# New orders and PSUM banks for the engines of a two-block adaLN kernel, expert results added straight into the output, padding transfers behind the table

**Profile.** How to read it: one execution, slowest core, us unless ns; L and a number is a source line. 1 busy time by engine, 2 the same in 40 slices (tenths; PEclk the granted TensorE clock), 3 DMA queues, 4 the chain that set the end, 5 groups by cost and what they waited for, 6 DMA issues and landing times. The chain is left out here.

```text
span 1851.3 us, 38699 instructions
## 1 busy us (share of the span) xinstructions
PE 1484.3 (80%) x11601; PEld 1174.7 (63%) x11601; DVE 1319.1 (71%) x2888; ACT 759.7 (41%) x1627; POOL 786.8 (43%) x1324
## 2 busy tenths in 40 slices
PE   3457777789898989898888888898888989882784
PEld 2235454577676767676676767676767767672773
DVE  5667768697978787887779686878878874541442
ACT  1332634545453544535253535445353625240220
POOL 1000142445454546353545444463535453636432
PEclk7667878899999999989798988999999988796887
DMA  6231313364646363636355553636363737552775
GB/s 191 77 119 62 109 64 97 130 205 150 208 149 209 122 209 105 209 134 189 134 167 180 155 186 118 216 105 202 132 201 126 223 127 210 176 170 89 246 229 166
DMA packets 205216, 291.44 MB, mean 157 GB/s; under 512 B 35840, under 2 KB 167936, under 8 KB 200864
## 3 DMA queue, kind: packets, MB, share of 16 engines
q1 hardware_dynamic: 172176, 251.01, 40.4%
q0 software_dynamic: 25824, 27.74, 7.2%
q10 hardware_dynamic: 7088, 11.29, 1.7%
HBM read 215.26 MB, written 70.91 MB: 155 GB/s over the span
## 5 line engine op out<-in xcount | busy, mean ns | idle before, releaser
L944 POOL DMA_INDIRECT acc<-ys,blk x134 | 225.6, 1684 | 443.5 <-issue 220.0
L1822 PE MATMUL bank<-xs_hi,wring 128*128 128x256 f32 x804 | 280.2, 348 | 71.8 <-DVE xs_lo L1509 54.5
L1462 DVE TENSOR_REDUCE mneg<-bank 128x2 f32<-128x512 f32 (+1 forms) x384 | 236.4, 684 | 37.1 <-PE bank L1705 32.2
L1824 PE MATMUL bank<-xs_lo,wring 128*128 128x256 f32 x804 | 241.3, 300 | 1.4 <-issue 1.4
L1823 PE MATMUL bank<-xs_hi,wring 128*128 128x256 f32 x804 | 241.7, 301 | 0.4 <-issue 0.4
L1822 PEld LDWEIGHTS bank<-xs_hi,wring 128*128 128x128 f32 x804 | 167.3, 208 | 114.5 <-DVE xs_lo L1509 49.4
L1838 PE MATMUL y_ps<-wring,h 128*128 128x128 f32 (+1 forms) x1608 | 235.1, 289 | 5.2 <-DVE h L1530 5.2
L1838 PEld LDWEIGHTS y_ps<-wring,h 128*128 128x128 f32 (+1 forms) x1608 | 206.5, 196 | 30.4 <-issue 11.6
L1131 ACT ACTIVATE arena<-bank 128x512 f32<-128x512 f32 x384 | 197.8, 607 | 50.3 <-PE bank L1705 39.3
L807 POOL TENSOR_TENSOR rstd_a<-ve_a,mhalf 128x4 f32<-128x4 f32 x48 | 54.7, 1139 | 328.5 <-DVE ve_a L1341 324.9
L1179 ACT ACTIVATE tt<-bank 128x512 f32<-128x512 f32 x201 | 120.0, 597 | 165.3 <-PE bank L1824 105.8
(11 more groups left out here) (253 smaller groups left out, 3003.2 us busy)
## 6 DMA issues: line engine op xcount, KB each, us to landing
wring<-w_all SPq DMA_DIRECT2D x201, 640.0 KB
blk<-queue SPq DMA_DIRECT2D x67, 272.0 KB
q_stack<-q_rows SPq DMA_DIRECT2D x16, 1024.0 KB
k_stack<-k_rows SPq DMA_DIRECT2D x16, 1024.0 KB
rows<-mod_rows SPq DMA_DIRECT2D x32, 384.0 KB, 5.4
q_rows<-qk_halves SPq DMA_DIRECT2D x48, 256.0 KB
k_rows<-qk_halves SPq DMA_DIRECT2D x48, 256.0 KB
w_all<-wring ACTq DMA_DIRECT2D x4, 1536.0 KB, 6.8
```

The lines of the kernel that those rows point to most:

```text
L944: send(g.indirect_dma_start(acc, bass.IndirectOffsetOnAxis(ap=blk[:, b, t, IDCOL:IDCOL + 1].bitcast(I32), axis=0), ys[:, b % 2, t, :], Non ...
L1462: frees(v.tensor_reduce(dst, ps.bank(use)[:].rearrange("p (h k) -> p h k", k=P if name[0] == "A" else S), AX, ALU.max, negate=True), use)
L1822: mm(dst[:, at], w_hi[:, w], xs_hi[:, b % 2, :], start=True, stop=False)
L1824: last = mm(dst[:, at], w_hi[:, w], xs_lo[:, b % 2, :], start=False, stop=True)
```

**Starting point.**

- measured time, median of 3: 1836.85 us (1833.61 to 1837.3)
- the profiled execution's own time: 1853.13 us
- its span: 1851.3 us
- TensorE busy: 1484.3 us, 80%
- TensorE weight loads: 1174.7 us, 63%
- VectorE busy: 1319.1 us, 71%
- ScalarE busy: 759.7 us, 41%
- Pool busy: 786.8 us, 43%
- mean granted TensorE clock: 0.877
- DMA: 291.44 MB, 157 GB/s on average

**Task.**

```python
x = L0_attn_X                                    # (32, 256, 128)
mod = (_silu(L0_c) @ L0_wmod).reshape(L0_c.shape[0], 6, 1, -1)
sa, ca, ga, sb, cb, gb = (mod[:, i] for ...)      # ga, gb kept at least 0.25 from zero
...
h = _layernorm(x, axis=-1) * (1 + ca) + sa
x = x + ga * _L0_attn_ref(h, ...)                 # one head, softmax over 256 keys
h = _layernorm(x, axis=-1) * (1 + cb) + sb
x = x + gb * _L0_ffn_ref(h, ...)                  # silu(gate) * up, down; blockwise FP4 of x, h and weights
...                                               # mod again, from L1_c and L1_wmod
h = _layernorm(x, axis=-1) * (1 + ca) + sa
x = x + ga * _L1_attn_ref(h, ...)                 # 16 causal heads over the reshaped sequence
h = _layernorm(x, axis=-1) * (1 + cb) + sb
x = x + gb * _L1_ffn_ref(h, ...)
return x

def _L1_ffn_ref(x, gate_w, w1, w2, w3):
    ...
    logits = xf @ gate_w.T                        # experts 4 to 7 are masked: 4 are left
    weights = jax.nn.softmax(logits, axis=-1)
    top_w, top_idx = jax.lax.top_k(weights, 2)
    top_w = top_w / jnp.sum(top_w, axis=-1, keepdims=True)
    cw = jnp.zeros((T, E)).at[jnp.arange(T)[:, None], top_idx].add(top_w)
    h = jax.nn.silu(jnp.einsum('td,edh->teh', xf, w1)) * jnp.einsum('td,edh->teh', xf, w3)
    y = jnp.einsum('teh,ehd->ted', h, w2)
    return jnp.einsum('te,ted->td', cw, y)
```

**Modification.** Four of the five order lists and the list of bank uses are written anew: the same pieces in another sequence, on the same seven banks, with the round cut at another place. The Pool's list stays. `acc` becomes a view of the output, and the copy at the end falls away; for padding rows, whose row numbers lie behind the output, the bounds check now leaves them out in place of adding them to spare rows. The eight transfers that fill the queue up with padding (`flush`) stand behind the table that follows the last scatter and no longer ahead of it. The diff is cut to the orders of SyncE and TensorE and the rest in full; those of ScalarE and VectorE and the bank list are changed in the same manner.

```diff
-USES = [(1, "W3", "A", 4, 2, 29), (0, "eg1", "D", 3, 0, 3), (1, "OT2", "D", 5, 1, 1), (1, "OT3", "D", 4, 1, 2),
...
+USES = [(1, "AT", "A", 4, 2, 30), (0, "eu1", "D", 5, 0, 4), (0, "eu2", "D", 6, 0, 6), (3, "U2", "D", 2, 3, 7),
...
 def sp_order(do):
 
     do(4, "load1"), do(0, "read"), do(0, "weights", 0), do(0, "blocks", 0), do(0, "weights", 1), do(0, "weights", 2)
-    do(0, "weights", 3), do(0, "weights", 4), do(2, "store_q"), do(0, "blocks", 1), do(0, "blocks", 2), do(2, "store_k")
-    do(1, "turn_att"), do(0, "weights", 5), do(2, "stack"), do(0, "weights", 6), do(2, "stack_v"), do(0, "weights", 7)
-    do(0, "weights", 8), do(0, "blocks", 3), do(0, "weights", 9), do(0, "weights", 10), do(1, "store3"), do(2, "load4")
-    do(2, "stack_max"), do(2, "load3"), do(0, "weights", 11), do(4, "load2")
+    do(0, "weights", 3), do(2, "store_q"), do(0, "weights", 4), do(0, "blocks", 1), do(2, "store_k"), do(1, "turn_att")
+    do(0, "weights", 5), do(0, "blocks", 2), do(2, "stack"), do(0, "weights", 6), do(0, "weights", 7), do(1, "store3")
+    do(0, "blocks", 3), do(0, "weights", 8), do(2, "stack_v"), do(0, "weights", 9), do(0, "weights", 10), do(2, "load3")
+    do(0, "weights", 11), do(2, "stack_max"), do(2, "load4"), do(4, "load2")
...
 def pe_order(do):
 
-    do(1, "weigh", 3), do(0, "gate", 1), do(1, "turn_out", 2), do(1, "turn_out", 3), do(0, "up", 0), do(0, "gate", 2)
-    do(1, "turn_att"), do(0, "up", 1), do(3, "gate0", 2), do(0, "up", 2), do(0, "down", 0), do(3, "gate0", 3), do(3, "up0", 2)
-    do(0, "down", 1), do(0, "down", 2), do(0, "lift", 1), do(3, "up0", 3), do(0, "lift", 2), do(4, "turn1"), do(0, "gate", 3)
-    do(4, "value0"), do(2, "value1"), do(0, "gate", 4), do(0, "up", 3), do(4, "key0"), do(0, "up", 4), do(0, "up", 5)
-    do(0, "gate", 5), do(1, "turn4"), do(0, "down", 3), do(1, "logits"), do(4, "query0"), do(0, "down", 4), do(2, "maxima", 0)
-    do(0, "gate", 6), do(3, "turn_h", 0), do(0, "up", 6), do(2, "maxima", 1), do(1, "ranks_in"), do(0, "down", 5)
-    do(3, "turn_h", 1), do(2, "maxima", 2), do(3, "turn_h", 2), do(4, "scores0", 0), do(2, "maxima", 3), do(4, "scores0", 1)
-    do(2, "maxima", 4), do(3, "turn_h", 3), do(2, "maxima", 5), do(0, "gate", 7), do(0, "lift", 3), do(3, "down0")
-    do(2, "turn_max"), do(0, "gate", 8), do(0, "up", 7), do(0, "up", 8), do(4, "probs0", 0), do(4, "probs0", 1)
-    do(0, "gate", 9), do(0, "down", 6), do(0, "gate", 10), do(0, "up", 9), do(4, "out0"), do(3, "turn3"), do(2, "rows", 0)
-    do(0, "down", 7), do(2, "rows", 1), do(0, "down", 8), do(0, "gate", 11), do(2, "rows", 2), do(0, "up", 10), do(0, "down", 9)
-    do(0, "up", 11), do(2, "weigh", 0), do(2, "rows", 3), do(2, "weigh", 1), do(2, "rows", 4), do(0, "down", 10)
-    do(2, "rows", 5), do(0, "down", 11), do(3, "key1"), do(3, "query1"), do(2, "turn_out", 0), do(4, "turn2"), do(1, "lift", 0)
-    do(2, "turn_out", 1), do(2, "weigh", 2), do(4, "gate0", 0), do(1, "gate", 0), do(4, "gate0", 1), do(4, "up0", 0)
-    do(4, "up0", 1)
+    do(1, "turn_att"), do(0, "up", 1), do(0, "up", 2), do(0, "down", 0), do(3, "up0", 2), do(3, "up0", 3), do(0, "lift", 1)
+    do(3, "gate0", 3), do(0, "down", 1), do(0, "down", 2), do(4, "turn1"), do(2, "value1"), do(4, "value0"), do(0, "gate", 3)
+    do(0, "gate", 4), do(0, "up", 3), do(4, "key0"), do(0, "up", 4), do(0, "gate", 5), do(0, "lift", 2), do(4, "query0")
+    do(0, "down", 3), do(1, "turn4"), do(4, "scores0", 0), do(0, "up", 5), do(1, "logits"), do(2, "maxima", 0)
+    do(3, "turn_h", 0), do(3, "turn_h", 1), do(0, "down", 4), do(2, "maxima", 1), do(0, "gate", 6), do(0, "down", 5)
+    do(2, "maxima", 2), do(1, "ranks_in"), do(0, "up", 6), do(2, "maxima", 3), do(3, "turn_h", 2), do(2, "maxima", 4)
+    do(3, "turn_h", 3), do(4, "scores0", 1), do(2, "maxima", 5), do(3, "down0"), do(0, "lift", 3), do(2, "turn_max")
+    do(0, "gate", 7), do(0, "up", 7), do(0, "gate", 8), do(4, "probs0", 0), do(4, "probs0", 1), do(0, "up", 8), do(0, "gate", 9)
+    do(4, "out0"), do(0, "down", 6), do(0, "up", 9), do(0, "gate", 10), do(3, "turn3"), do(2, "rows", 0), do(0, "down", 7)
+    do(2, "rows", 1), do(0, "down", 8), do(2, "rows", 2), do(0, "down", 9), do(0, "gate", 11), do(0, "up", 10), do(0, "up", 11)
+    do(2, "weigh", 0), do(2, "rows", 3), do(2, "turn_out", 0), do(2, "weigh", 1), do(2, "rows", 4), do(0, "down", 10)
+    do(2, "rows", 5), do(3, "key1"), do(2, "turn_out", 1), do(0, "down", 11), do(3, "query1"), do(4, "turn2"), do(1, "lift", 0)
+    do(2, "weigh", 2), do(4, "gate0", 0), do(4, "gate0", 1), do(4, "up0", 0), do(4, "up0", 1), do(2, "weigh", 3)
+    do(1, "gate", 0), do(2, "turn_out", 2), do(2, "turn_out", 3), do(1, "up", 0), do(4, "gate0", 2), do(1, "gate", 1)
+    do(1, "gate", 2)
...
@@ -455,7 +455,7 @@
         mod_rows = nc.dram_tensor("mod_rows", [NB, 8 * P], F32).ap()
         w_all = nc.dram_tensor("w_all", [EXP * UNITS, P, UNITW], F32).ap()
         queue = nc.dram_tensor("queue", [QROWS, ROWW], F32).ap()
-        acc = nc.dram_tensor("acc", [DUMP + SLOTS, P], F32).ap()
+        acc = out.rearrange("b s d -> (b s) d")
 
 
         q_rows, k_rows = [nc.dram_tensor(n, [TILES, 32, NH, P], F32).ap() for n in ("q_rows", "k_rows")]
@@ -749,10 +749,7 @@
             turns(sp, sp_order, dict(load1=load1, load2=load2, load3=load3, load4=load4, store3=store3, read=read, blocks=blocks, weights=weights, store_q=store_q, store_k=store_k, stack=stack, stack_v=stack_v,
                            stack_max=stack_max, turn_att=turn_att))
             sp.wait_ge(added.sem, 16 * (2 * BLOCKS * (GROUPS_MOE - 1) + 2 * (LAST_STEPS // UNITS)))
-            for n in range(4):
-                at = NB * S // 4 * n
-                sp.dma_start(out.rearrange("b s d -> (b s) d")[at:at + NB * S // 4], acc[at:at + NB * S // 4]).then_inc(s_done, 16)
-            sp.wait_ge(s_done, 16 * 4)
+            sp.wait_ge(x3_stored.sem, x3_stored.at(Turn(None, PAIRS - 1), 1))
 
         @block.gpsimd
         def _(pool):
@@ -942,7 +939,7 @@
                 pool.sem_inc(s_past, 1)
                 for t in range(2):
                     send(g.indirect_dma_start(acc, bass.IndirectOffsetOnAxis(ap=blk[:, b, t, IDCOL:IDCOL + 1].bitcast(I32), axis=0),
-                                              ys[:, b % 2, t, :], None, bounds_check=DUMP + SLOTS - 1, oob_is_err=True,
+                                              ys[:, b % 2, t, :], None, bounds_check=DUMP - 1, oob_is_err=False,
                                               compute_op=ALU.add), added)
 
             def flush():
@@ -958,13 +955,13 @@
                         g.indirect_dma_start(queue, bass.IndirectOffsetOnAxis(ap=pad_place[:, 2 * e + h:2 * e + h + 1], axis=0),
                                              padt[:, h, :], None, bounds_check=QROWS - 1, oob_is_err=True).then_inc(s_flushed, 16)
 
-            def scatter_and_flush(it):
-                scatter(it)
-                if it.reg is None and it.plus == PAIRS - 1:
+            def table_and_flush(it):
+                make_table(it)
+                if it.reg is None and it.plus == PAIRS - 2:
                     flush()
 
             turns(pool, pool_order, dict(stats1=stats1, stats2=stats2, stats3=stats3, stats4=stats4, modulate4=modulate4, route=route,
-                                         scatter=scatter_and_flush, table=make_table, add_rows=add_rows))
+                                         scatter=scatter, table=table_and_flush, add_rows=add_rows))
 
         @block.scalar
         def _(act):
```

More of the change, by code:

```diff
@@ L133, in act_order @@
 def act_order(do):
[L135 to L143, removed]
@@ L146, in dve_order @@
-def dve_order(do):
[L148 to L160, removed]
@@ new lines, in act_order @@
+    do(0, "gate", 2), do(0, "lift", 1), do(3, "gate0", 3), do(4, "norm1"), do(4, "turn1"), do(0, "gate", 3), do(2, "value1")
+    do(0, "gate", 4), do(1, "norm4"), do(0, "gate", 5), do(4, "query0"), do(4, "key0"), do(0, "lift", 2), do(1, "turn4")
+    do(1, "logits"), do(3, "turn_h", 0), do(3, "turn_h", 1), do(4, "scores0", 0), do(0, "gate", 6), do(2, "carry")
+    do(1, "ranks_out"), do(3, "turn_h", 2), do(3, "turn_h", 3), do(2, "turn_max"), do(4, "scores0", 1), do(0, "gate", 7)
+    do(0, "lift", 3), do(4, "probs0", 0), do(4, "probs0", 1), do(0, "gate", 8), do(0, "gate", 9), do(3, "norm3")
@@ new lines, in act_order @@
+    do(0, "gate", 10), do(3, "turn3"), do(2, "rows", 0), do(2, "rows", 1), do(2, "rows", 2), do(0, "gate", 11), do(4, "norm2")
+    do(2, "weigh", 0), do(2, "rows", 3), do(2, "weigh", 1), do(2, "rows", 4), do(2, "rows", 5), do(3, "key1"), do(3, "query1")
+    do(4, "turn2"), do(1, "lift", 0), do(2, "weigh", 2), do(4, "gate0", 0), do(4, "gate0", 1), do(2, "weigh", 3)
+    do(1, "gate", 0), do(1, "gate", 1), do(4, "gate0", 2), do(2, "turn_att")
+def dve_order(do):
+    do(4, "stats1"), do(3, "gate0", 0), do(3, "up0", 0), do(3, "gate0", 1), do(3, "up0", 1), do(3, "quantise_h", 0, 0)
```

(12 more changed lines are left out.)

**Effect.** Change in run time: -3.0%.

| | before | after |
|---|---|---|
| measured time, median of 4 | 1835.86 us (1833.61 to 1837.3) | 1779.43 us (1777.94 to 1781.64) |
| ratio, 95% interval | | 0.9695 (0.9678 to 0.9711) |
| the profiled execution's own time | 1853.13 us | 1781.64 us |
| its span | 1851.3 us | 1779.9 us |
| TensorE busy | 1484.3 us | 1460.5 us |

The account below looks back on a forecast made before the run. The prediction took the pipelined middle, with TensorE nearly always busy, and a tail of load, product and addition, then the output copy, as bounds: 1836.85 - (15 + 4 + 10 = 29) = about 1808 us, range 1780 to 1834 us.

Parts of the forecast that it names:

- the copy: Copy of the accumulator into the output at the kernel's end: 15.7 us, all on the path, counted as 15 us gained.
- the padding transfers: Transfers holding the Pool queue in the tail: behind the table they free it 11.8 us sooner, 4 us counted as gained.
- the orders and banks: TensorE's waits in the pipelined middle: 46 us over 1000 us, about a fifth, 10 us, counted as gained.
- the final wait: Wait at the kernel's end that still stands against the 15.7 us of the copy, so 15 us were taken.
- its likeliest case: The forecast time of the whole kernel, 1808 us, in a range of 1780 to 1834 us; faster by over 0.2%: 0.86.

**Why the prediction had the direction right and the size wrong.**

The forecast was 1808 us, 29 us faster, in a range of 1780 to 1834. It was a sum of 15 us for the copy, 4 us for the padding transfers and 10 us for the orders and banks. Measured were 1779.43 us against 1835.86, ratio 0.9695 (0.9678 to 0.9711), 56 us.

**The main cause is the new orders and banks.** Alone, with the copy and the padding transfers as before, they took 1797.74 us against 1830.94, 33 us less by the medians and 35.5 by the ratio of 0.9806. Nine rounds of the loop last 857.3 us in that run, and 885.3 us in a run with the orders of before: 3.1 us a round, 31 us in the ten rounds. Of the 28.0 us in nine rounds, about 11 are TensorE working less at its lower clock level (an estimate, worked out below), 9 the same matmuls taking less time at the same clock, and 8 less idle time.

**The copy: 15 us forecast, about 13 measured.** With the additions made in the output and no copy, and nothing else changed, the kernel took 1820.06 us against 1830.79: 10.7 us by the medians, 13.5 by the ratio of 0.9926 (0.9904 to 0.9947), whose interval is 9.7 to 17.6 us. The trace says 13.2 us: the end follows the last addition by 5.7 us in place of 18.9. The prediction took the 15.7 us between the first copy issued and the end as all on the path, less a little for the final wait; 2.5 us of them stay without a copy.

**The padding transfers: 4 us forecast, 6.6 to 6.8 measured.** The prediction saw that they hold Pool for 11.8 us, and took 4, since the additions stand behind them and behind the table wherever they are put. That holds for the first addition only. With the transfers moved behind the table as well, the ratio went from 0.9926 to 0.989, which is 6.6 us. The two intervals overlap, but from the start of the last scatter to the end it took 150.7 us in place of 157.5, 6.8 us less. The first addition starts 22.8 us behind that scatter and not 23.4; the fourth block's starts after 46.6 us and not 51.8. TensorE's longest wait for the blocks that the table names fell from 27.6 to 13.8 us, and VectorE's for an addition from 29.0 to 24.7. TensorE is ahead with the later blocks, and the prediction gave that no share; the late first addition keeps the gain below the 13.8 us.

**The orders and banks: 10 us forecast, 33 to 35 measured. This is the step that failed.** The prediction took the wait of the expert products for the low part of their inputs, 27.6 us in 600, scaled it to 46 us in 1000 and took a fifth, since a wait that moves is found again elsewhere. For the idle time that came out near: TensorE's idle time in nine rounds went from 98.6 to 90.8 us, 7.8 us of the 28.0. It left out the busy time. TensorE does the same 6400 matmuls and is busy 766.5 in place of 786.7 us, 20.1 us less, and the sum had no term for that. Two things make it up. At the lower clock level TensorE is busy 82.0 us in place of 104.1, which is worth about 11 us if the work takes half as long at the upper one (an estimate). The other 9 us are not the clock's: with the part at the lower level halved, the new orders need 725 to 727 us in three traces and those of before 730 to 735 us in five, so their sign is sure and their size rough. Which neighbours in the sequence save them was not tried, and stays open.

**Where TensorE's waits lie moves the clock, even where their sum stays.** In a round of before TensorE stands 4.1 us, and from the third matmul behind it on they last 0.41 in place of 0.28 us, the lower of the two levels (1.2 and 2.4 GHz). The Trainium skill, page "TensorE: Matmul & The Clock Gate", section "Part 1: The HAM clock gate", says that the array is slowed down unless it is kept busy; the trace agrees, with 0.41 against 0.28 us. With VectorE's round cut at another place and its sequence untouched, the idle time stayed (97.6 for 98.6 us), yet TensorE was busy 70.4 and not 104.1 us at the lower level and 16.1 us less in all, and nine rounds took 17.1 us less. The whole kernel gained 9.7 us; some 7 of the 17.1 us are the distance of the two profiled executions from their medians. Nor is it the longest wait alone that decides: with one bank changed besides, the longest wait went from 3.8 to 2.8 us and the idle time fell by 5.7, but the busy time rose by 6.3 us, 83.8 us of it at the lower level. What the clock's part is on average would take traces of several executions of each kernel, and there is one of each.

**Where the waits went.** Before, in the round looked at, TensorE had 3.1 us of work between turning a block and the first product that needs its low part (850.03 to 853.17), and VectorE's loop turn of 4.5 us fell in between: 4.1 us of standing, and as much in most rounds (36.6 us in nine, most of it in one wait a round). In the new orders 6 us of other work lie there (839.98 to 846.00), and even with VectorE's round cut ahead of the low part again, that part was ready 2 us early. That kernel took 1770.57 us, a ratio of 0.9654 (0.9626 to 0.9683), no slower than the changed kernel. So it is not the place of VectorE's cut that the new orders gain by. Moving the cut in the old orders gave only 9.7 us, since TensorE then stood 3.72 us for the next PSUM bank that VectorE empties behind the turn; with that bank changed, it stood 2.76 us for the one after. The new orders and banks leave no wait longer than 2.7 us in the middle, where the longest had 4.3. What each of their parts gives, VectorE's list, TensorE's, ScalarE's, SyncE's or the banks, was not tried one by one, and stays open.

**The range.** The time lies 0.6 us below the range, which had 28 us of room under its likeliest case. The three parts add up without loss (0.9926 x 0.9964 x 0.9806 = 0.9698), so the error of 23 to 25 us in the orders' term went straight into the sum, with 2.6 us of the padding transfers' on the same side and 1.5 to 2 us of the copy's on the other.

**What to carry to other kernels.**

When a kernel's orders are changed, read the busy time of TensorE over the same rounds as well as its idle time, and split it by the granted clock: moving one wait of 4 us left the idle sum as it was here and still changed how long the matmuls took, and the sequence gave something at the same clock too. Find where each engine's loop turns (idle time with no releaser ahead of the first piece of its list), and give the engine that waits for it more independent work, and banks that were freed long ago, than the turn lasts. And for a wait in the tail, measure from a fixed event, such as the last scatter, to the end: here TensorE's wait fell by 13.8 us and VectorE's by 4.3, and the end came 6.8 us sooner, which neither wait says alone.

**What the runs showed of the hardware.**

The turn of VectorE's loop is not cheap: the profile has 4.53 us without a releaser at the seam of its list (where the last piece is followed by the first) in the kernel before, 4.04 us with the seam moved, and in the new orders

```profile
847.36 0.17 DVE L1343 COPY mp<-modt 128x4 f32 x1 [2.90 <-issue]
```

2.90 us, and 1.98 us with the seam put back ahead of the low part. That it is the turn is shown by the move: no piece changed its place in the sequence, and the gap went with the seam. The Trainium skill, page "Advanced Engine Details and Errata", section "Control Flow Timing", gives a compare-and-branch about 108 ns. The branch alone is therefore not it; what fills the rest, and why it lasts from 2 to 4.5 us, no run here shows. TensorE's own list shows no gap of this kind at its seam in the round of before looked at: the last products of the list run from 859.62 to 861.67 us, and the first of the list starts at 861.60.

Additions into the output tensor cost Pool as much as into an internal one: the mean of the 134 indirect additions is 1684 ns before, 1684 ns with the additions in the output alone, where the bounds check leaves the padding rows out, and 1666 ns after.
